# Gathering the late rows of B in two parts around A_down's, and converting A_down one unit later

## The chip, the cores and the metric

The kernel runs on one core of one Trainium2 chip. The metric is device time in microseconds (us) of one launch. A core has five engines that run side by side, each with its own instruction stream, and that meet only at semaphores: PE (TensorE, matrix products), ACT (ScalarE), DVE (VectorE), POOL (GpSimd) and SP (which only issues transfers here). Transfers between HBM and the on-chip memory are issued by SP, by ACT and by POOL. POOL is the only one that gathers rows by an index.

## What is computed

An FFN with silu gating and a low-rank adapter (LoRA) chosen per batch entry, then an int4-quantised linear layer and a residual. Shapes: x is 8 x 128 x 512, F is 1376, the adapter's rank is 16, and there are 16 adapters to choose from.

```python
def lora_add(base, inp, A, B):
    Ab = A[layer_idx][lora_indices]
    Bb = B[layer_idx][lora_indices]
    t = jnp.einsum('bri,bni->bnr', Ab, inp)
    return base + jnp.einsum('bor,bnr->bno', Bb, t) * SCALE
gate = lora_add(jnp.einsum('bnh,fh->bnf', x, W_gate), x, A_gate, B_gate)
up = lora_add(jnp.einsum('bnh,fh->bnf', x, W_up), x, A_up, B_up)
act = jax.nn.silu(gate) * up
down = lora_add(jnp.einsum('bnf,hf->bnh', act, W_down), act, A_down, B_down)
...
out = x + einsum('bsi,oi->bso', down, dequantised W) + bias
```

## The kernel before, in words

**Tiling.** F is cut into 11 tiles j = 0 to 10 of 128 rows (tile 1 is short, 96 rows), and the 1024 tokens into two halves h of 512. A pair of tile and half is a unit u, 22 in all: units 0 to 3 are tiles 0 and 1 (order 0,1 for the first half, 0,1 for the second), and from unit 4 on, unit u is tile u // 2 and half u % 2. Every float32 operand is split into a high part that a cast makes (ACT) and a low part, the difference (DVE). A product is then three products: high by high, high by low, low by high.

**A unit on PE.** `weights(u, g)` (line 728) makes 11 matmuls of 512 columns for gate and 11 for up. `adapters(u)` (lines 737 and 741) adds the product of B's rows of this tile (`b_stack`, 96 rows) with the projected tokens `t_stack`, and one last weight product for each. Gate and up lie in PSUM then. ACT makes `silu` from gate (line 388), DVE multiplies it with up into `actf` (line 533), ACT casts it to `act_hi` (line 393), DVE subtracts into `act_lo` (line 539). `project_act(u)` (lines 752 and 754) multiplies the activation with A_down's rows of the tile, `ad_st`, into a sum that runs over all tiles. The first such calls, for units 0 and 1, stand on PE right behind unit 5, and wait for `act_done` 4 (DVE's product of unit 3) and for `ad_loed` 1 (A_down's first half, split). Those of units 2, 3 and 4 stand behind unit 6, and from there on one follows each unit.

**The rows that depend on the indices.** POOL gathers them, one indirect DMA after the other, all through one helper (line 315): first A of gate and up (`a_nat`), then for each of the 4 pairs of batch entries B's rows of tiles 0 to 2 (`b_early`, 3 KB a row, 96 rows), then for each of the 8 batch entries A_down's rows (`ad_raw`, 704 bytes a row, 128 rows), then for each pair B's rows of tiles 3 to 10 (`b_late`, 8 KB a row), and last B_down's (`bd_nat`). B's parts land in `b_raw`. Each part has one semaphore, which counts all its gathers: no tile of B_late is free before all 4 gathers have landed.

**The order on ACT and DVE** is written out by hand. For B's tile j, `b_part(j)` is a cast on ACT (`b_hi`, line 365, 96 x 1024) that waits for the part's gathers, and an instruction on DVE (`b_stack`, line 498). From unit 2 on both engines run through the same list: for unit u the silu or product; then, with j = u // 2, `b_part(j + 2)` for an even u and `w_part(j + 2)` (the split of the weight tile, lines 359 and 491) for an odd one; then the cast or difference of the activation. At u = 2, at the end of that unit's list, stands the split of A_down: two casts on ACT (line 440) that wait for all 8 gathers of `ad_raw`, and two differences on DVE (line 614). So `b_part(3)`, the first that needs B's late rows, stands inside unit 2's list, ahead of A_down's split and of everything of unit 3.

**Weights.** SP loads the tiles of gate's and up's weights, 512 KB each (line 238). Tile 2's load is issued once B's early rows have landed, tiles 3 and 4 right behind it, and each later one when the slot it goes to has been split.

Of the kernel before, what the change touches and what calls it, by code (L numbers as in the profile page):

```python
# [12 lines left out]
P = 128  # L13
# [5 lines left out]
PAIRS = NB // 2  # L19
KT = H // P  # L20
FT = -(-F // P)
# [4 lines left out]
UNITS = 2 * FT  # L26
KL = 3 * Q
EARLY = 3
LORA_SCALE = 0.5
WARM_UPS = 9  # L30


def adaln_ffn(nc, x, x_t, idx, w_gu, a_gu, b_early, b_late, a_dn, b_dn, w_dn, w_tail, wq, zs, bias, out):
    x_flat = x.rearrange("b t h -> (b t) h")
    out_flat = out.rearrange("b t h -> (b t) h")

    with ExitStack() as ctx:
# [13 lines left out]
        def at(name, place, shape, dt=F32, plus=0):  # L51
            return nc.alloc_sbuf_tensor_at(name, shape, dt, offset=places[place] + plus)
# [21 lines left out]
        b_raw = at("b_raw", "act", [P, PAIRS, FT, 2 * P])  # L74
# [18 lines left out]
        rows = at("rows", "act", [P, PAIRS + 1], U32, small + 192)  # L93
# [53 lines left out]
        def sem(name):  # L147
            return ctx.enter_context(nc.semaphore(name))
# [3 lines left out]
        w_landed = [sem(f"w_landed{s}") for s in range(3)]  # L152
        idx_landed = sem("idx_landed")
        a_landed, ad_landed, bd_landed = sem("a_landed"), sem("ad_landed"), sem("bd_landed")
        b_landed = [sem("b_early_landed"), sem("b_late_landed")]
        wl_landed, bd_moved = sem("wl_landed"), sem("bd_moved")
        wd_landed = [sem(f"wd_landed{s}") for s in range(2)]
        wq_landed, bias_landed = sem("wq_landed"), sem("bias_landed")
# [47 lines left out]
        def of_half(ap, h):  # L206

            return ap[:, h * NB // 2:(h + 1) * NB // 2, :, :].rearrange("p b c r -> p c b r")
# [88 lines left out]
        @block.gpsimd  # L297
        def _(pool):
            nc.gpsimd.iota(ranks[:, :], pattern=[[0, 2], [1, R]], base=0, channel_multiplier=0,
                           allow_small_or_imprecise_dtypes=True).then_inc(cols_made, 1)  # L300
            nc.gpsimd.iota(pcol[:, :], pattern=[[0, 1]], base=0, channel_multiplier=1,
                           allow_small_or_imprecise_dtypes=True).then_inc(cols_made, 1)
            pool.wait_ge(mask_made, 1)
            nc.gpsimd.affine_select(out=mask[0:2 * Q, :], in_=mask[0:2 * Q, :], compare_op=ALU.is_ge, fill=0.0,
                                    base=0, pattern=[[-R, 4], [0, T]], channel_multiplier=1).then_inc(mask_made, 1)
            pool.wait_ge(mask_made, 2)
            nc.gpsimd.affine_select(out=mask[0:2 * Q, :], in_=mask[0:2 * Q, :], compare_op=ALU.is_ge, fill=0.0,
                                    base=R - 1, pattern=[[R, 4], [0, T]], channel_multiplier=-1
                                    ).then_inc(mask_made, 1)
            pool.wait_ge(ident_made, 1)  # L310
            nc.gpsimd.affine_select(out=ident[:, :], in_=ident[:, :], compare_op=ALU.not_equal, fill=1.0, base=0,
                                    pattern=[[-1, P]], channel_multiplier=1).then_inc(ident_made, 1)

            def gather(dst, table, at_row, landed):
                nc.gpsimd.indirect_dma_start(out=dst, out_offset=None, in_=table,  # L315
                                             in_offset=bass.IndirectOffsetOnAxis(ap=at_row, axis=0)
                                             ).then_inc(landed, 16)

            pool.wait_ge(rows_made, 2)
            gather(a_nat[:, :, :].rearrange("p c m -> p (c m)"), a_gu, rows[:, PAIRS:PAIRS + 1], a_landed)  # L320
            pool.wait_ge(x_landed[2 * KT - 1], 16)
            for p in range(PAIRS):
                gather(b_raw[0:KL, p, 0:EARLY, :].rearrange("p j m -> p (j m)"), b_early, rows[0:KL, p:p + 1],
                       b_landed[0])
            pool.wait_ge(ids_made, 2)
            for b in range(NB):
                gather(ad_raw[:, b, :, :].rearrange("p j r -> p (j r)"), a_dn, ids[:, b:b + 1], ad_landed)
            for p in range(PAIRS):
                gather(b_raw[0:KL, p, EARLY:FT, :].rearrange("p j m -> p (j m)"), b_late, rows[0:KL, p:p + 1],
                       b_landed[1])  # L330
            gather(bd_nat[:, :], b_dn, rows[:, PAIRS:PAIRS + 1], bd_landed)

            pool.wait_ge(wl_loed, 2)
            pool.wait_ge(wq_landed, 16)
            for k in range(KT):
                nc.gpsimd.tensor_copy(wq_val[:, k, :], wq_int[:, k, :]).then_inc(wq_floated, 1)  # L336
                pool.wait_ge(wq_floated, k + 1)
                pool.wait_ge(zs_landed[k % 2], 16 * (k // 2 + 1))
                nc.gpsimd.tensor_tensor(wq_val[:, k, :], wq_val[:, k, :], zs_in[k % 2][:, 0, :], ALU.subtract
                                        ).then_inc(wq_zeroed, 1)  # L340
                pool.wait_ge(wq_zeroed, k + 1)
                nc.gpsimd.tensor_tensor(wq_val[:, k, :], wq_val[:, k, :], zs_in[k % 2][:, 1, :], ALU.mult
                                        ).then_inc(wq_scaled, 1)
            pool.wait_ge(bias_landed, 16)
            for n in range(NB):
                pool.wait_ge(res_landed[n], 16)
                nc.gpsimd.tensor_tensor(res[:, n, :], res[:, n, :], bias_t[:, :], ALU.add).then_inc(biased, 1)  # L347

        @block.scalar
        def _(act):  # L350
# [4 lines left out]
            def w_part(j):  # L355
                act.wait_ge(w_landed[j % 3], 16 * ((j + 2) // 3))
                if j >= 3:
                    act.wait_ge(unit_done, 2 * (j - 1) if j > 3 else 3)
                nc.scalar.copy(w_hi[:, w_slot(j), :, :, :], w_raw[:, j % 3, :, :, :]).then_inc(w_hied, 1)

            def b_part(j):
                act.wait_ge(b_landed[j >= EARLY], PAIRS * 16)
                if j:
                    act.wait_ge(b_stacked, j)
                nc.scalar.copy(b_hi[0:KL, :, :], b_raw[0:KL, :, j, :]).then_inc(b_hied, 1)  # L365
# [17 lines left out]
            def silu_part(u):  # L383
                j, h, m = tile_of(u), half_of(u), rows_of(tile_of(u))
                act.wait_ge(gate_done, u + 1)
                if u >= 2:
                    act.wait_ge(act_done, u - 1)
                nc.scalar.activation(silu[0:m, u % 2, :], unit_ps[u][0][0:m, :], ACT.Silu).then_inc(silu_done, 1)  # L388
# [6 lines left out]
            def wd_part(t):  # L395
                act.wait_ge(wd_landed[t % 2], 16 * (t // 2 + 1))
                if t >= 2:
                    act.wait_ge(down_done, 2 * (t - 1))
                nc.scalar.copy(wd_hi[t % 2][:, :, :], wd_raw[t % 2][:, :, :]).then_inc(wd_hied, 1)
# [26 lines left out]
            for u in range(2, UNITS):  # L426
                j = u // 2
                silu_part(u)
                if j + 2 < FT:
                    if u % 2 == 0:  # L430
                        b_part(j + 2)
                    else:
                        w_part(j + 2)
                if u == 12:
                    wd_part(0)
                act_part(u)
                if u == 2:
                    act.wait_ge(ad_landed, NB * 16)
                    for h in range(2):
                        nc.scalar.copy(ad_st[:, h, :, 0, :, :], of_half(ad_raw, h)).then_inc(ad_hied, 1)  # L440
# [39 lines left out]
        def _(dve):  # L480
# [67 lines left out]
            nc.vector.memset(silu[:, 0, 0:P], 0.0).then_inc(scratch_set, 1)  # L548
            nc.vector.memset(mask[0:2 * Q, :], LORA_SCALE).then_inc(mask_made, 1)
            nc.vector.memset(ident[:, :], 0.0).then_inc(ident_made, 1)  # L550
# [47 lines left out]
            for u in range(2, UNITS):  # L598
                j = u // 2
                up_part(u)  # L600
                if j + 2 < FT:
                    if u % 2 == 0:
                        b_part(j + 2)
                    else:
                        w_part(j + 2)
                if u == 12:
                    wd_part(0)
                if u == 15:
                    dve.wait_ge(bd_moved, PAIRS * 16)
                act_part(u)  # L610
                if u == 2:
                    for h in range(2):
                        dve.wait_ge(ad_hied, h + 1)
                        nc.vector.tensor_tensor(ad_st[:, h, :, 1, :, :], of_half(ad_raw, h),
                                                ad_st[:, h, :, 0, :, :].bitcast(F32), SUB).then_inc(ad_loed, 1)
# [290 lines left out]
```

## Time and profile before

| | us |
|---|---|
| median of 3 runs | 247.24 (246.38 to 247.36) |
| profiled execution, its own time | 247.55 |
| span of its trace | 245.4 |
| PE busy | 232.7 (95% of the span) |
| DVE busy | 100.1 (41%) |
| ACT busy | 80.0 (33%) |
| POOL busy | 47.4 (19%) |

The span is the time from the first to the last instruction of the trace; 2.15 us of the profiled execution's own time lie outside it. Busy shares are means over the whole span. The row with PE's clock gives the clock that was granted in each of 40 slices of 6.1 us, in tenths of full speed (2.4 GHz; the other level is 1.2 GHz). In a timeline the first number of a row is the start of the first instruction in us from the start of the span, the second how long the row's instructions lasted together, and a bracket gives the idle time of the engine before it and what ended it. PE's instructions overlap: a matmul of 512 columns is listed with 0.39 us, but the next one starts about 0.23 us after it.

### The profile page before, as it was taken

How to read it: one execution, taken by the hardware profiler on the slowest of the kernel's cores; microseconds unless marked ns; L12 is line 12 of the kernel's file. 1: busy time of each engine (PE TensorE's matmuls, PEld its weight loads, DVE VectorE, ACT ScalarE, POOL GpSimd, SP SyncE). 2: the span in 40 equal slices, each digit the busy share in tenths (PEclk: the TensorE clock that was granted, in tenths of full speed). 3: DMA queues.
4: the chain of work that ended last, by engine and by line, in shares of the span. 5: the costliest groups of instructions: out<-in, count | busy, mean ns of one | idle time of the engine just before them, and what ended most of it. 6: DMA issues, size and time to landing. Idle time of an engine off the chain costs nothing.

```text
span 245.4 us, 2867 instructions
## 1 busy us (share of the span) xinstructions
PE 232.7 (95%) x1130; PEld 197.1 (80%) x1130; DVE 100.1 (41%) x138; ACT 80.0 (33%) x120; POOL 47.4 (19%) x47
## 2 busy tenths in 40 slices
PE   8999999049999999999999999999999999999995
PEld 7889988038888888888888888888888888888885
DVE  4974871195444444453333321168330711103222
ACT  5854760383333333533333111176300600000000
POOL 3487740000000000000000000001993000960000
PEclk9999999857999999999999999999999999999999
DMA  6968499419211020300000000077520002701232
GB/s 215 390 198 301 115 270 229 94 37 306 109 43 45 12 73 3 128 0 0 3 0 0 0 3 0 0 279 276 182 98 0 0 3 79 263 0 43 87 118 97
DMA packets 9164, 25.15 MB, mean 103 GB/s; under 512 B 1344, under 2 KB 2240, under 8 KB 8640
## 3 DMA queue, kind: packets, MB, share of 16 engines
q1 hardware_dynamic: 7408, 18.88, 22.0%
q0 software_dynamic: 1312, 5.83, 8.9%
q10 hardware_dynamic: 432, 0.27, 0.4%
q8 instruction: 9, 0.15, 0.2%
q14 instruction: 3, 0.02, 0.0%
HBM read 22.62 MB, written 2.10 MB: 101 GB/s over the span
## 4 chain that ended last, share of the span: by engine, by line
PE 78%; DMA 8%; POOL 7%; issue 2%; SPq 2%; DVE 2%; ACT 0%; DVEq 0%
PE gate_ps L728 17%; PE up_ps L728 16%; PE gate_ps L803 11%; PE up_ps L803 11%; DMA b_raw<-in_b_late,rows 6%; POOL ad_raw L315 4%; PE gate_ps L836 4%; POOL b_raw L315 3%; PE up_ps L836 3%; PE td_ps L752 2%; PE td_ps L754 2%; PE td_ps L836 2%; DMA x_raw<-in_x_t 2%; PE gate_ps L737 2%; PE up_ps L737 2%
## 5 line engine op out<-in xcount | busy, mean ns | idle before, releaser
L533 DVE TENSOR_TENSOR actf<-up_ps,silu 128x512 f32<-128x512 f32 (+1 forms) x21 | 14.5, 689 | 60.2 <-ACT silu L388 60.2
L388 ACT ACTIVATE silu<-gate_ps 128x512 f32<-128x512 f32 (+1 forms) x21 | 12.6, 598 | 70.5 <-PE gate_ps L741 70.3
L336 POOL CAST wq_val<-wq_int 128x512 f32<-128x512 int32 x4 | 4.9, 1226 | 136.4 <-DVE wl_lo L643 136.4
L728 PE MATMUL gate_ps<-xt_hi,w_hi 128*128 128x512 f32 x72 | 20.4, 406 | 0.0
L498 DVE SCALAR_TENSOR_TENSOR b_stack<-b_hi,lo_rows,b_raw 96x1024 fp32r<-96x1024 f32 x11 | 14.1, 1280 | 15.4 <-ACT b_hi L365 15.4
L728 PE MATMUL gate_ps<-xt_lo,w_hi 128*128 128x512 f32 x72 | 20.1, 402 | 0.0
L728 PE MATMUL up_ps<-xt_hi,w_hi 128*128 128x512 f32 x72 | 19.3, 389 | 0.0
L728 PE MATMUL up_ps<-xt_lo,w_hi 128*128 128x512 f32 x72 | 19.2, 389 | 0.0
L752 PE MATMUL td_ps<-act_hi,ad_st 128*128 128x512 f32 (+1 forms) x22 | 9.3, 422 | 8.9 <-DVE actf L533 8.9
L728 PEld LDWEIGHTS gate_ps<-xt_lo,w_hi 128*128 128x128 f32 x72 | 14.1, 196 | 3.2
L728 PEld LDWEIGHTS gate_ps<-xt_hi,w_hi 128*128 128x128 f32 x72 | 14.0, 196 | 3.2
L365 ACT CAST b_hi<-b_raw 96x1024 fp32r<-96x1024 f32 x11 | 11.5, 1041 | 15.6 <-DMA b_raw<-in_b_late,rows 10.9
L539 DVE TENSOR_TENSOR act_lo<-actf,act_hi 128x512 fp32r<-128x512 f32 (+1 forms) x22 | 14.9, 683 | 2.7 <-ACT act_hi L393 2.7
L728 PEld LDWEIGHTS up_ps<-xt_hi,w_hi 128*128 128x128 f32 x72 | 13.5, 188 | 2.8
L728 PEld LDWEIGHTS up_ps<-xt_lo,w_hi 128*128 128x128 f32 x72 | 13.5, 188 | 2.8
L393 ACT CAST act_hi<-actf 128x512 fp32r<-128x512 f32 (+1 forms) x22 | 13.6, 617 | 5.7 <-DVE actf L533 5.6
L728 PE MATMUL gate_ps<-xt_hi,w_lo 128*128 128x512 f32 x54 | 15.3, 392 | 0.0
L728 PE MATMUL up_ps<-xt_hi,w_lo 128*128 128x512 f32 x54 | 15.2, 389 | 0.0
L347 POOL TENSOR_TENSOR res<-res,bias_t 128x512 f32<-128x512 f32 x8 | 10.0, 1295 | 22.3 <-DMA res<-in_x 22.3
L728 PEld LDWEIGHTS gate_ps<-xt_hi,w_lo 128*128 128x128 f32 x54 | 10.4, 193 | 2.2
L752 PEld LDWEIGHTS td_ps<-act_hi,ad_st 128*128 128x128 f32 (+1 forms) x22 | 4.4, 202 | 9.5 <-DVE actf L533 9.3
L728 PEld LDWEIGHTS up_ps<-xt_hi,w_lo 128*128 128x128 f32 x54 | 10.1, 188 | 2.1
(162 smaller groups left out, 454.3 us busy)
## 6 DMA issues: line engine op xcount, KB each, us to landing
w_raw<-in_w_gu SPq DMA_DIRECT2D x10, 512.0 KB, 3.8
wd_raw<-in_w_dn SPq DMA_DIRECT2D x4, 640.0 KB, 4.6
x_raw<-in_x_t SPq DMA_DIRECT2D x8, 256.0 KB, 4.1
zs_in<-in_zs SPq DMA_DIRECT2D x4, 512.0 KB, 5.1
res<-in_x SPq DMA_DIRECT2D x8, 256.0 KB, 4.3
out_y<-res SPq DMA_DIRECT2D x7, 256.0 KB, 2.0
wq_int<-in_wq SPq DMA_DIRECT2D x1, 1024.0 KB, 5.3
wl_raw<-in_w_tail SPq DMA_DIRECT2D x4, 192.0 KB, 4.3
```

Source lines behind the costliest of these rows:

```text
L315: nc.gpsimd.indirect_dma_start(out=dst, out_offset=None, in_=table, in_offset=bass.IndirectOffsetOnAxis(ap=at_row, axis=0)).then_inc(lande ...
L347: nc.gpsimd.tensor_tensor(res[:, n, :], res[:, n, :], bias_t[:, :], ALU.add).then_inc(biased, 1)
L365: nc.scalar.copy(b_hi[0:KL, :, :], b_raw[0:KL, :, j, :]).then_inc(b_hied, 1)
L388: nc.scalar.activation(silu[0:m, u % 2, :], unit_ps[u][0][0:m, :], ACT.Silu).then_inc(silu_done, 1)
L393: nc.scalar.copy(toks(act_hi, j, h)[0:m], by_pair(actf[0:m, u % 2, :])).then_inc(act_hied, 1)
L498: nc.vector.scalar_tensor_tensor(out=b_stack[0:KL, :, j, :], in0=b_hi[0:KL, :, :].bitcast(F32), scalar=lo_rows[0:KL, 0:1], in1=b_raw[0:KL, ...
L533: nc.vector.tensor_tensor(actf[0:m, u % 2, :], unit_ps[u][1][0:m, :], silu[0:m, u % 2, :], ALU.mult).then_inc(act_done, 1)
L539: nc.vector.tensor_tensor(toks(act_lo, j, h)[0:m], by_pair(actf[0:m, u % 2, :]), toks(act_hi, j, h)[0:m].bitcast(F32), SUB).then_inc(act_l ...
L728: mm(ps[:, :], w[:, w_slot(j), k, g, :], v[:, k, cols_of(h)], start=n + k == 0, stop=False)
L752: mm(td_ps[h][:, :], w, toks(act_hi, j, h)[0:m], start=j == 0, stop=False, skip_group_check=True)
L803: mm(ps[:, :], w[s][:, i, :], toks(v, LONG[i], h), start=n + i == 0, stop=False)
L836: last = mm(ps[:, cols], v[:, t, n * P:(n + 1) * P], w[:, t, cols], start=c == 0, stop=c == 3 * KT - 1)
```

## The change

The table of B's rows of tiles 3 to 10 becomes two tables: `b_mid` with tiles 3 to 5 (3 KB a row, as `b_early`) and `b_late` with tiles 6 to 10 (5 KB a row). Both are cut on the host, outside the measured time. POOL gathers `b_mid` ahead of A_down's rows and `b_late` behind them, each with a semaphore of its own; `b_part(j)` waits for the one of its tile. The split of A_down moves on ACT and on DVE from the end of unit 2's list to the end of unit 3's. The computation is the same.

```diff
 EARLY = 3
+MID = 6
...
-        b_landed = [sem("b_early_landed"), sem("b_late_landed")]
+        b_landed = [sem("b_early_landed"), sem("b_mid_landed"), sem("b_late_landed")]
...
             for p in range(PAIRS):
                 gather(b_raw[0:KL, p, 0:EARLY, :].rearrange("p j m -> p (j m)"), b_early, rows[0:KL, p:p + 1],
                        b_landed[0])
+            for p in range(PAIRS):
+                gather(b_raw[0:KL, p, EARLY:MID, :].rearrange("p j m -> p (j m)"), b_mid, rows[0:KL, p:p + 1],
+                       b_landed[1])
             pool.wait_ge(ids_made, 2)
             for b in range(NB):
                 gather(ad_raw[:, b, :, :].rearrange("p j r -> p (j r)"), a_dn, ids[:, b:b + 1], ad_landed)
             for p in range(PAIRS):
-                gather(b_raw[0:KL, p, EARLY:FT, :].rearrange("p j m -> p (j m)"), b_late, rows[0:KL, p:p + 1],
-                       b_landed[1])
+                gather(b_raw[0:KL, p, MID:FT, :].rearrange("p j m -> p (j m)"), b_late, rows[0:KL, p:p + 1],
+                       b_landed[2])
...
             def b_part(j):
-                act.wait_ge(b_landed[j >= EARLY], PAIRS * 16)
+                act.wait_ge(b_landed[(j >= EARLY) + (j >= MID)], PAIRS * 16)
...
                 act_part(u)
-                if u == 2:
+                if u == 3:
                     act.wait_ge(ad_landed, NB * 16)
...
                 act_part(u)
-                if u == 2:
+                if u == 3:
                     for h in range(2):
                         dve.wait_ge(ad_hied, h + 1)
```

On POOL, between the gather of A of gate and up and that of B_down, the rows before were these (`rows` and `ids` are the lists of row numbers):

```order
L315 DMA a_nat<-in_a_gu,rows 128x1024
L315 DMA b_raw<-in_b_early,rows 96x768 x4
L315 DMA ad_raw<-in_a_dn,ids 128x176 x8
L315 DMA b_raw<-in_b_late,rows 96x2048 x4
L315 DMA bd_nat<-in_b_dn,rows 128x512
```

and now they are these:

```order
L316 DMA a_nat<-in_a_gu,rows 128x1024
L316 DMA b_raw<-in_b_early,rows 96x768 x4
L316 DMA b_raw<-in_b_mid,rows 96x768 x4
L316 DMA ad_raw<-in_a_dn,ids 128x176 x8
L316 DMA b_raw<-in_b_late,rows 96x1280 x4
L316 DMA bd_nat<-in_b_dn,rows 128x512
```

Four gathers are new, ahead of A_down's eight; the last four carry 1280 values a row and not 2048.

On DVE, from the product of unit 2 to that of unit 4, before (the product of unit 3 is the one that reads `td_ps`):

```order
L533 TENSOR_TENSOR actf<-up_ps,silu 128x512
L498 SCALAR_TENSOR_TENSOR b_stack<-b_hi,lo_rows,b_raw 96x4x256
L539 TENSOR_TENSOR act_lo<-actf,act_hi 128x2x256
L614 TENSOR_TENSOR ad_st<-ad_raw,ad_st 128x11x64 x2
L533 TENSOR_TENSOR actf<-td_ps,silu 96x512
L491 TENSOR_TENSOR w_lo<-w_raw,w_hi 128x1024
L539 TENSOR_TENSOR act_lo<-actf,act_hi 96x2x256
L533 TENSOR_TENSOR actf<-up_ps,silu 128x512
```

and now:

```order
L537 TENSOR_TENSOR actf<-up_ps,silu 128x512
L502 SCALAR_TENSOR_TENSOR b_stack<-b_hi,lo_rows,b_raw 96x4x256
L543 TENSOR_TENSOR act_lo<-actf,act_hi 128x2x256
L537 TENSOR_TENSOR actf<-td_ps,silu 96x512
L495 TENSOR_TENSOR w_lo<-w_raw,w_hi 128x1024
L543 TENSOR_TENSOR act_lo<-actf,act_hi 96x2x256
L618 TENSOR_TENSOR ad_st<-ad_raw,ad_st 128x11x64 x2
L537 TENSOR_TENSOR actf<-up_ps,silu 128x512
```

The two differences of A_down moved behind three instructions of unit 3. ACT's order changes in the same way.

## Rows read from the trace of the kernel before

**Rows 1.** The page: length of the trace, and PE's granted clock in 40 slices.

```profile
span 245.4 us, 2867 instructions
...
PEclk9999999857999999999999999999999999999999
```

**Rows 2.** Waits: engine, line, releaser: us in total, times, the longest.

```profile
ACT b_hi L365 <- DMA b_raw<-in_b_late,rows: 10.9, 1, 10.9
...
PE td_ps L752 <- DVE actf L533: 8.9, 1, 8.9
```

**Rows 3.** Timeline of PE, 20 to 75 us: start, length, what, idle before.

```profile
42.88 0.40 PE L741 MATMUL up_ps<-xt_hi,w_lo 128*128 128x512 f32 x1
52.23 0.80 PE L752 MATMUL td_ps<-act_hi,ad_st 128*128 128x512 f32 x1 [8.95 <-DVE actf L533]
...
58.35 1.08 PE L728 MATMUL up_ps<-xt_hi,w_hi 128*128 128x512 f32 x4
...
61.80 0.39 PE L752 MATMUL td_ps<-act_hi,ad_st 128*128 128x512 f32 x1
...
65.69 1.07 PE L728 MATMUL up_ps<-xt_hi,w_hi 128*128 128x512 f32 x4
```

**Rows 4.** Stretches: us, busy time by engine, then PE's clock, DMA share, GB/s.

```profile
43.30:52.20 8.90, 0.00 (x0) 0.00 (x0) 4.11 (x6) 4.35 (x6) 0.00 (x0) 0.74 0.26 60
52.20:58.40 6.20, 6.17 (x16) 4.90 (x17) 6.20 (x8) 4.71 (x7) 0.00 (x0) 0.55 0.65 208
```

**Rows 5.** Timeline of ACT, 8 to 75 us.

```profile
25.94 1.05 ACT L359 CAST w_hi<-w_raw 128x1024 fp32r<-128x1024 f32 x1
...
35.47 0.60 ACT L388 ACTIVATE silu<-gate_ps 128x512 f32<-128x512 f32 x1 [1.15 <-PE gate_ps L741]
47.01 1.04 ACT L365 CAST b_hi<-b_raw 96x1024 fp32r<-96x1024 f32 x1 [10.95 <-DMA b_raw<-in_b_late,rows]
47.96 0.61 ACT L393 CAST act_hi<-actf 128x512 fp32r<-128x512 f32 x1
48.48 1.45 ACT L440 CAST ad_st<-ad_raw 128x704 fp32r<-128x704 f32 x2
```

**Rows 6.** Timeline of DVE, 8 to 75 us.

```profile
19.78 1.28 DVE L498 SCALAR_TENSOR_TENSOR b_stack<-b_hi,lo_rows,b_raw 96x1024 fp32r<-96x1024 f32 x1 [1.96 <-ACT b_hi L365]
...
36.87 0.69 DVE L533 TENSOR_TENSOR actf<-up_ps,silu 128x512 f32<-128x512 f32 x1
48.09 1.28 DVE L498 SCALAR_TENSOR_TENSOR b_stack<-b_hi,lo_rows,b_raw 96x1024 fp32r<-96x1024 f32 x1 [10.53 <-ACT b_hi L365]
49.29 0.68 DVE L539 TENSOR_TENSOR act_lo<-actf,act_hi 128x512 fp32r<-128x512 f32 x1
49.89 1.68 DVE L614 TENSOR_TENSOR ad_st<-ad_raw,ad_st 128x704 fp32r<-128x704 f32 x2
51.50 0.68 DVE L533 TENSOR_TENSOR actf<-td_ps,silu 96x512 f32<-96x512 f32 x1
52.10 1.21 DVE L491 TENSOR_TENSOR w_lo<-w_raw,w_hi 128x1024 fp32r<-128x1024 f32 x1
```

**Rows 7.** Timeline of POOL: the gathers, 0 to 60 us.

```profile
15.92 1.40 POOL L315 DMA_INDIRECT ad_raw<-in_a_dn,ids  x1 [0.30 <-issue]
...
20.13 1.75 POOL L315 DMA_INDIRECT ad_raw<-in_a_dn,ids  x1 [0.30 <-issue]
...
31.89 1.17 POOL L315 DMA_INDIRECT b_raw<-in_b_late,rows  x1 [0.30 <-issue]
```

**Rows 8.** Transfers of 19.2:19.5, 18.6:18.8, 29:31, 33:34: count, KB, us to landing.

```profile
ad_raw<-in_a_dn,ids POOLq DMA_INDIRECT x1, 5.7
...
w_raw<-in_w_gu SPq DMA_DIRECT2D x1, 512.0 KB, 3.3
...
w_raw<-in_w_gu SPq DMA_DIRECT2D x1, 512.0 KB, 11.3
...
b_raw<-in_b_late,rows POOLq DMA_INDIRECT x1, 15.1
```

More of the change, by code:

```diff
@@ L28, with adaln_ffn @@
 EARLY = 3
+MID = 6
 LORA_SCALE = 0.5
 WARM_UPS = 9
-def adaln_ffn(nc, x, x_t, idx, w_gu, a_gu, b_early, b_late, a_dn, b_dn, w_dn, w_tail, wq, zs, bias, out):
+def adaln_ffn(nc, x, x_t, idx, w_gu, a_gu, b_early, b_mid, b_late, a_dn, b_dn, w_dn, w_tail, wq, zs, bias, out):
     x_flat = x.rearrange("b t h -> (b t) h")
@@ L886 @@
         'b_early': b_gu[:, :, :EARLY].reshape(-1, EARLY * 2 * P),
-        'b_late': b_gu[:, :, EARLY:].reshape(-1, (FT - EARLY) * 2 * P),
+        'b_mid': b_gu[:, :, EARLY:MID].reshape(-1, (MID - EARLY) * 2 * P),
+        'b_late': b_gu[:, :, MID:].reshape(-1, (FT - MID) * 2 * P),
         'a_dn': a_dn.reshape(-1, FT * R),
```

## The prediction

> **What bounds the kernel now.** I read the page first, then the waits, then PE's timeline, then those of the engines behind the one wait that matters. PE is at work almost all the time. The row of its clock dips at one place only, the slices from 43 to 61 us [rows 1]. The waits say why: PE waits once for long, 8.9 us, and ACT once for a transfer, 10.9 us for B's late rows [rows 2]. PE's timeline puts its wait at the first `project_act`, behind unit 5 [rows 3]. When PE comes back at 52.23 us it runs slow: the granted clock was 0.74 over the idle stretch and 0.55, nearly the 1.2 GHz level, from 52.2 to 58.4 [rows 4].
>
> The wait is one chain. B's late rows land at 46.99 us (the last gather was issued at 31.89 and took 15.1) [rows 7, 8]. ACT stands idle until then in front of `b_hi` of tile 3; behind it come DVE's `b_stack`, unit 2's activation, A_down's split, and only then unit 3's product, which ends at 52.18 [rows 5, 6]. PE needs that product and A_down's split, and none of what it waits for needs B's tiles 3 to 10 itself: they only stand ahead in ACT's and DVE's lists. From landing to PE's restart: 52.23 - 46.99 = 5.24 us.
>
> **What the wait costs, clock included.** I take the time from the last matmul of unit 5, start 42.88, to the first up matmul of unit 6, start 58.35: 15.47 us [rows 3]. Undisturbed, there would be one matmul step, then 4 matmuls of `project_act` and 11 of gate. The step comes from one unit later: from 61.80 to 65.69 there are 6 and 11 such matmuls, 3.89 / 17 = 0.229 us each [rows 3]. So 16 x 0.229 = 3.66 us, and the loss is 15.47 - 3.66 = **11.8 us**: 9.1 of standing still and 2.7 of the slow clock behind it. This is the most that the change can take away there.
>
> **Part 1, four gathers more, ahead of A_down's.** POOL's gathers go back to back, with 0.30 us between them. The slots stay where they are in time: A_down's 8 gathers and the first 4 of B's late rows held the 12 slots that start at 15.92, ..., 20.13 (the fourth), ..., 31.89 (the twelfth) [rows 7]. Now `b_mid` has the first four and A_down the other eight. The four new ones do cost POOL time, since the rest of the queue is about 5 us later (the first four slots, 15.92 to 21.88 and 0.30), but no compute waits on POOL before the late stage.
>
> - `b_mid`, last issue 20.13. The transfer of that slot took 5.7 or less before; the worst gather of the trace took 15.1 [rows 8]. It lands between 25 and 35.2 us. ACT asks for it when unit 2's silu is done, near 36.0 [rows 5]. Covered even at the worst row: cost nothing. That is why I expect the 10.9 us wait of ACT to vanish whole.
> - `ad_raw`, last issue 31.89, landing at 37.6 by the 5.7 row and at 47.0 by the 15.1 row. I take the 5.7: it is the slowest of the small A_down gathers, taken while two weight loads were landing, and in the new place only one is under way. The 15.1 belongs to gathers of 8 KB rows that queue behind one another.
> - `b_late`, now five tiles of eight, issued some 5 us later. By 15.1 us from an issue near 37 it lands by about 52. Tile 6 is asked for in unit 8's list, when PE is near 63 (below): covered. B_down's gather stands behind it; SP waits for that ahead of the load of weight tile 7, which is used after 80. Covered too, by some 20 us.
>
> **Part 2, the order of ACT and DVE.** With B's rows there, I walk both lists from where the trace leaves them. The next instruction starts some 0.08 us before the listed end of the one ahead [rows 6], and hand-overs between engines cost about 0.04. DVE: product of unit 2 at 36.87 (as before), `b_stack` of tile 3 from 37.48, `act_lo` 38.68, product of unit 3 from 39.28 to 39.96, `w_lo` of tile 3 39.88, `act_lo` 41.01, then A_down's halves, of 0.88 each, at 41.61 and 42.42. ACT is ahead: `b_hi` 35.96, `act_hi` 37.6, silu of unit 3 38.1, `w_hi` of tile 3 38.6, `act_hi` 40.0, A_down's casts from 40.5. A_down's first half is split at **42.5**, and the product of unit 3 is there at 39.96.
>
> PE is ready for `project_act` at 42.88 + 0.23 = 43.11. So the slack is 0.6 us, small but there, and the wait goes to nothing. For A_down's landing: from the start of its first cast to PE it takes 0.77 + 0.04 + 0.88 + 0.04 = 1.73 us, so it may land as late as 41.3, 3.7 us after the 37.6 above.
>
> What is late next? Behind the two calls PE makes unit 6. Its weights were split at 41.1 (`w_lo`), its B at 38.8. The second half of A_down (43.3) is asked for at about 50. Unit 7 needs the product of unit 4 (43.9), unit 8 the weights of tile 4 (about 47.4), and PE gets there at 51.5 and 57.9 (a unit is 26 steps' worth, 5.9 us, and a `project_act` 0.47). After this wait the trace shows PE waiting for nothing else, and what follows keeps its distances: all of it moves up by 11.8 us. The A_down split one unit later costs nothing of its own: ahead of it DVE has 2.3 us of unit 3 more, which lie in PE's unit 5.
>
> **Part 3, what the earlier gathers meet.** Weight tile 2 was issued at 18.69 us and landed 3.3 later, near 22.0; ACT takes it at 25.94 [rows 5, 8]. Now the last two gathers of `b_mid`, 0.6 MB, are under way at the same time, where 0.2 MB of A_down's were. The nearest row of a weight load beside gathers of B is that of tile 5: 11.3 us [rows 8], but against 3.1 MB of them. From 3.3 to 11.3, I take about 5, landing near 24: still ahead of 25.94. Cost nothing; at 11.3 it would land at 30.0. ACT's list slips by 4.1 then. PE, which needs `b_stack` of tile 2 in unit 4, has a little in hand there, for which I allow 0.9: a loss of 3.2 us, 4.1 at the most.
>
> A row against the change: the gather at 20.13 took 1.75 us, where the one at 31.89 took 1.17. DVE's `b_stack` ran from 19.78 to 21.06, and the gather ended 0.8 us behind it, as if it had begun then [rows 6, 7]. The one at 15.92 is long in the same way. This kernel's gathers are thus held up by some of DVE's instructions, up to one instruction each. The Trainium skill, SBUF — State Buffer, section "Who interferes with whom", states the rule: a DVE instruction with two SBUF inputs contends with a GpSimd instruction that reads SBUF, and `b_stack` is such a one. By that rule more of the later gathers could be caught, and the sum would be rival 2's; with the slots as the trace has them it stays as below.
>
> **The sum.** 247.55 - 11.8 = 235.75 us for a profiled execution, whose own time stands 0.3 above the median of the runs; by the median it would be 235.4. I say **235.7 us**.
>
> **The rivals.**
>
> 1. *The weights of tile 2 come late.* For it: the 11.3 row, and one set of transfer engines for both. Against it: the backlog is a fifth of that one. It gives up to 235.75 + 3.2 = 239.0. The Trainium skill, DMA: Bandwidth & Descriptors, section "Issuing engines are not separate DMA queues", has the transfers of all issuers run on the same 16 engines and interleave, which by itself asks for some slip. Chance 0.12.
> 2. *A_down's rows come late, and PE waits for them at the same place.* If all 12 slots were as long as the longest, 1.75 + 0.30 us, the last would be issued 11 slots on, at 15.92 + 22.6 = 38.5, land at 44.2 by the 5.7 row, and PE would start at 45.9, 2.8 us late: 238.6, and up to 241.3 with the whole 2.7 of the clock. With the slots as they are and the landing at 15.1, PE would start at 48.7: 241.3 to 244.0. For it: the held-up gathers. Against it: twelve such slots in a row would take 24.6 us, and they took 17.1 (15.92 to 33.06) with the same instructions of DVE beside them as now. Chance 0.13, most of it below 239.
> 3. *Slower than before.* Both ends of rival 2 together: the last gather issued at 38.5 and landing 15.1 later, at 53.6. PE would start at 55.3, 12.2 us late where it now is 9.1: 250.7. It decides from a landing at 52.23 - 1.73 = 50.5 us on, 13 us later than I expect. Chance 0.02.
> 4. *The lists of ACT and DVE are slower than I walked them.* The 0.6 us of slack go, and PE waits 0.5 to 2 us for A_down's split: 236.2 to 238. Chance 0.07.
> 5. *It doesn't do what it says*: ACT waits for something else in front of `b_hi`, since B's new table lands no earlier. Time as before, 247. Chance 0.01.
>
> **How the numbers follow.** The forecast, 235.0 to 236.4, has 0.65. The range reaches from 234.8 to 239.0: it takes in rivals 1 and 4, and the milder half of 2. Left out are the rest of 2, and 3 and 5. A measurement of this kernel can tell 0.5% (1.2 us) from no change: below 246.0 is faster, and only 3 and 5 are not. Faster 0.96, same 0.015, slower 0.025.
>
> **What would show each step.** Right: ACT has no wait for a transfer in front of `b_hi` of tile 3, and the cast starts near 36; the twelfth of the slots still starts near 31.9, and holds A_down; A_down's casts start near 40.5; PE's `project_act` of unit 0 starts at 43.1 with no idle time; the clock row has no dip; PE's first up matmul of unit 6 starts near 46.5. Wrong: an idle time of PE in units 4 or 5 with `w_hi` of tile 2 or `b_stack` as releaser (rival 1), or at `project_act` with A_down's transfer behind it (rivals 2 and 3) or without one (rival 4). I would be off the other way only if PE had other losses in the stretch from 43 to 58 us than those I counted.

## The result, and the profile after

The changed kernel takes 235.61 us (median of 6 runs, 235.42 to 237.04), the kernel before 246.97 (6 runs, 245.65 to 247.36). The ratio is 0.956, interval 0.953 to 0.959. In a second comparison, on another occasion, it was 236.17 us (6 runs, 235.22 to 237.83), ratio 0.960 (0.956 to 0.964). The profiled execution took 235.42 us, its span 233.2. In two of the experiments below (all of B first; tile 3 alone in the middle) the executions fell into a shorter and a longer group, with the clock at 1.00 or 0.99 in the mean; their traces are of the longer one.

The page, which answers to [rows 1]: the dip of the clock between 43 and 61 us is gone.

```profile
span 233.2 us, 2871 instructions
...
PEclk9999999999999999999999999999999999999999
```

PE's timeline of the changed kernel, behind unit 5, answers to [rows 3]:

```profile
42.53 0.40 PE L745 MATMUL up_ps<-xt_hi,w_lo 128*128 128x512 f32 x1
42.76 0.39 PE L756 MATMUL td_ps<-act_hi,ad_st 128*128 128x512 f32 x1
...
46.20 1.07 PE L732 MATMUL up_ps<-xt_hi,w_hi 128*128 128x512 f32 x4
```

There is no bracket on the second row: the 8.95 us of idle time are gone. From the last matmul of unit 5 to the first up matmul of unit 6 it is 46.20 - 42.53 = 3.67 us, where it was 15.47: 11.80 less. The two profiled executions differ by 247.55 - 235.42 = 12.13. The other 0.33 us were there already by 42.5 us, where PE is 0.35 ahead: its first matmuls of 512 columns stand 0.23 to 0.31 us apart here, and 0.43 to 0.56 in the profile of before, at a place that the change doesn't touch.

ACT's and DVE's timelines of the changed kernel [rows 5, 6]: B of tile 3, A_down's two casts, and the weights of tile 2; then A_down's two differences.

```profile
25.90 1.05 ACT L363 CAST w_hi<-w_raw 128x1024 fp32r<-128x1024 f32 x1
...
35.61 1.04 ACT L369 CAST b_hi<-b_raw 96x1024 fp32r<-96x1024 f32 x1
...
40.22 1.46 ACT L444 CAST ad_st<-ad_raw 128x704 fp32r<-128x704 f32 x2
```

```profile
41.31 1.68 DVE L618 TENSOR_TENSOR ad_st<-ad_raw,ad_st 128x704 fp32r<-128x704 f32 x2
```

B of tile 3 is cast at 35.61 with no wait ahead of it (before: 47.01, after 10.95 of idle time). A_down's first half is split at 41.31 + 0.88 = 42.19, and PE asks for it at 42.76: 0.57 us of slack.

POOL's gathers and the landings of the changed kernel [rows 7, 8]: the third of B's early gathers, the last of the middle ones, the last of A_down's; then their landings in us after issue, of weight tile 2 (issued at 20.25), of the last middle gather and of A_down's last.

```profile
13.75 2.16 POOL L316 DMA_INDIRECT b_raw<-in_b_early,rows  x1 [0.30 <-issue]
...
21.54 1.87 POOL L316 DMA_INDIRECT b_raw<-in_b_mid,rows  x1 [0.30 <-issue]
...
33.12 0.95 POOL L316 DMA_INDIRECT ad_raw<-in_a_dn,ids  x1 [0.30 <-issue]
```

```profile
w_raw<-in_w_gu SPq DMA_DIRECT2D x1, 512.0 KB, 5.5
...
b_raw<-in_b_mid,rows POOLq DMA_INDIRECT x1, 9.7
...
ad_raw<-in_a_dn,ids POOLq DMA_INDIRECT x1, 2.6
```

B's middle rows land at 31.2, 4.4 us ahead of their use, and A_down's at 35.7, 4.5 ahead. The weights of tile 2 land at 25.75, and ACT takes them at 25.90: nothing left there.

### The profile page after: what moved, and what is told of

Read it like the earlier page. It is cut to its first block, busy times and chain, and to the rows that moved or that the text cites. A ratio compares the mean times of both kernels' runs of the same rounds, so it can differ in the third digit from the quotient of the medians.

```text
span 233.2 us, 2871 instructions
## 1 busy us (share of the span) xinstructions
PE 229.2 (98%) x1130; PEld 194.4 (83%) x1130; DVE 100.1 (43%) x138; ACT 79.7 (34%) x120; POOL 55.4 (24%) x51
## 4 chain that ended last, share of the span: by engine, by line
PE 97%; DMA 1%; ACT 0%; DVE 0%; issue 0%
PE gate_ps L732 19%; PE up_ps L732 19%; PE gate_ps L807 11%; PE up_ps L807 11%; PE gate_ps L840 4%; PE up_ps L840 3%; PE td_ps L717 2%; PE td_ps L840 2%; PE gate_ps L741 2%; PE td_ps L756 2%; PE td_ps L758 2%; PE up_ps L741 2%; PE up_ps L745 2%; PE gate_ps L745 2%; DMA x_raw<-in_x_t 1%; PE gate_ps L717 1%
## 5 line engine op out<-in xcount | busy, mean ns | idle before, releaser
L732 PE MATMUL gate_ps<-xt_hi,w_hi 128*128 128x512 f32 x72 | 19.6, 393 | 0.0
L732 PE MATMUL gate_ps<-xt_lo,w_hi 128*128 128x512 f32 x72 | 19.3, 389 | 0.0
L732 PE MATMUL up_ps<-xt_hi,w_hi 128*128 128x512 f32 x72 | 19.2, 389 | 0.0
L732 PE MATMUL up_ps<-xt_lo,w_hi 128*128 128x512 f32 x72 | 19.2, 389 | 0.0
L732 PEld LDWEIGHTS gate_ps<-xt_lo,w_hi 128*128 128x128 f32 x72 | 13.5, 188 | 3.0
L732 PEld LDWEIGHTS gate_ps<-xt_hi,w_hi 128*128 128x128 f32 x72 | 13.5, 188 | 3.0
L495 DVE TENSOR_TENSOR w_lo<-w_raw,w_hi 128x1024 fp32r<-128x1024 f32 x9 | 11.0, 1221 | 1.7 <-ACT w_hi L363 1.7
L640 DVE TENSOR_TENSOR dt_lo<-up_ps,dt_hi 128x512 fp32r<-128x512 f32 x4 | 2.8, 692 | 20.8 <-ACT dt_hi L460 20.8
```

Source lines behind the costliest of these rows:

```text
L495: nc.vector.tensor_tensor(w_lo[:, w_slot(j), :, :, :], w_raw[:, j % 3, :, :, :], w_hi[:, w_slot(j), :, :, :].bitcast(F32), SUB).then_inc(w ...
L732: mm(ps[:, :], w[:, w_slot(j), k, g, :], v[:, k, cols_of(h)], start=n + k == 0, stop=False)
```

## The experiments

### The split alone, the move alone

The split alone is the changed kernel with this edit in both lists, ACT's and DVE's:

```diff
-                if u == 3:
+                if u == 2:
```

> The gathers as in the changed kernel, but A_down's split left at the end of unit 2's list. Theory 1 (the earlier landing of B's tiles 3 to 5 does it all): A_down's rows landed near 35.7 us in the changed kernel and ACT comes to their cast near 37.9, so nobody waits; A_down's split is done near 41, the product of unit 3 near 41.5, PE is ready at 42.8. 235.6 us, no idle time on PE behind unit 5, ratio to the kernel before 0.955. Theory 2 (the move is needed as well, since A_down's rows come too late for unit 2's list): PE waits 1 us or more at its first product with A_down, 237 or more.

236.1 us (4 runs, 235.68 to 236.88), ratio 0.957 (0.952 to 0.962). PE has no idle time behind unit 5. The split brings the whole gain; the move isn't needed for it. (No run takes the split itself apart: a middle part with a semaphore of its own, but gathered behind A_down's rows, was not tried.) ACT waited 1.5 us for weight tile 2, which landed 7.1 us after its issue, and PE idled 0.49 in unit 4.

The kernel before with the opposite edit (`u == 2` to `u == 3`):

> The kernel before, its gathers unchanged, with A_down's split moved from unit 2's list to unit 3's. Theory 1 (the wait is for B's late rows, landing at 47 us, and all that stands behind): the product of unit 3 comes earlier and A_down's split later; walking the lists from 47.0, its first half is done near 53.1 instead of 51, and PE restarts at 53.1 instead of 52.2: 247.9, ratio 1.004. Theory 2 (the place of A_down's split is part of the gain): some us faster than the kernel before.

247.69 us (10 runs, 246.28 to 249.21) against 246.37, ratio 1.005 (1.001 to 1.008). Theory 1: without the split the move gains nothing, and costs about 1 us, since it puts more work of ACT and DVE between B's landing and PE's restart. In its trace PE idles for 10.8 us and restarts at 53.84, 6.19 behind the start of `b_hi` of tile 3 (47.65); before it was 5.22 (52.23 - 47.01). So 0.97 us are the move's, and the other 0.64 of the later restart a later landing.

### What the slow clock cost

```diff
+FILL = 36
...
                 if u == 5:
+                    pe.wait_ge(act_done, 3)
+                    for _ in range(FILL):
+                        mm(gate_ps[2][:, :], xt_hi[:, 0, 0:P], xt_hi[:, 0, cols_of(0)], start=True, stop=True)
                     pe.wait_ge(act_done, 4)
```

> The kernel before, with 36 matmuls of 512 columns more behind unit 5, ahead of the first product with A_down, into a free bank; their result is not used. They take 36 x 0.229 = 8.2 us, inside the wait of 9.1. Theory 1 (2.7 of the 11.8 us are the slow clock that follows PE's standing still): PE restarts at 52.2 as before but at full speed, clock row without a dip, 247.0 - 2.7 = 244.3. Theory 2 (the slow stretch from 52 to 58 us has another cause, such as the transfers that run then): 247.0.

244.1 us (4 runs, 243.25 to 244.85) against 246.37, ratio 0.989 (0.984 to 0.994). PE's timeline, with the filling on its first row, and the stretch from 52.2 us:

```profile
42.87 8.35 PE L787 MATMUL gate_ps<-xt_hi 128*128 128x512 f32 x36
52.17 0.50 PE L753 MATMUL td_ps<-act_hi,ad_st 128*128 128x512 f32 x1 [0.95 <-DVE actf L534]
...
55.72 1.07 PE L729 MATMUL up_ps<-xt_hi,w_hi 128*128 128x512 f32 x4
```

```profile
52.20:58.40 6.20, 6.20 (x28) 5.15 (x29) 6.20 (x8) 4.68 (x7) 0.00 (x0) 1.00 0.67 213
```

PE restarts when it did before (52.17 and 52.23), and reaches unit 6's up matmuls at 55.72 and not 58.35: 2.6 us (the medians differ by 2.3). The granted clock is 1.00 where it was 0.55 [rows 4], beside the same transfers (213 and 208 GB/s). Theory 1: the slow stretch came from the standing still; beside the same transfers, but with PE at work until shortly before, it isn't there.

### A_down's rows last

```diff
+            for p in range(PAIRS):
+                gather(b_raw[0:KL, p, MID:FT, :]..., b_late, rows[0:KL, p:p + 1], b_landed[2])
             pool.wait_ge(ids_made, 2)
             for b in range(NB):
                 gather(ad_raw[:, b, :, :]..., a_dn, ids[:, b:b + 1], ad_landed)
-            for p in range(PAIRS):
-                gather(b_raw[0:KL, p, MID:FT, :]..., b_late, rows[0:KL, p:p + 1], b_landed[2])
```

> The changed kernel, but with all of B's rows ahead of A_down's: early, mid, late, then A_down's 8 gathers. Theory 1 (rival 2 of the prediction: A_down's rows late): the last A_down gather is issued near 40 us behind 2 MB of B's rows, lands near 46 to 48; PE's restart is 1.73 us behind the landing, so it waits 5 to 7 us, and the clock costs up to 2.7 more: 241 to 245. Theory 2 (A_down's small gathers don't queue behind B's): landing near 42, 1 us of waiting, 236.6. In both, if weight tile 2 (landed at 25.75 us in the changed kernel, taken at 25.90) comes later beside more of B's rows, ACT shows a wait for it.

237.29 to 241.26 us (4 runs). The two shorter ones, 237.29 and 239.01, give the ratio 0.966 (0.959 to 0.973); the profiled execution took 240.9. ACT at A_down's casts, and PE at its first product with them and at unit 6's up matmuls:

```profile
44.73 1.46 ACT L444 CAST ad_st<-ad_raw 128x704 fp32r<-128x704 f32 x2 [2.18 <-DMA ad_raw<-in_a_dn,ids]
```

```profile
46.53 0.47 PE L756 MATMUL td_ps<-act_hi,ad_st 128*128 128x512 f32 x1 [1.74 <-issue]
...
51.63 1.09 PE L732 MATMUL up_ps<-xt_hi,w_hi 128*128 128x512 f32 x4
```

The mechanism is rival 2's, and the step from landing to PE is 1.80 us, as worked out (1.73). The landing is 44.7, between the two expectations. The price is about twice the wait: the last matmul of unit 5 starts at 44.39, so to 51.63 it is 7.24 us where the changed kernel has 3.67. Of these 3.57 us more, 1.9 are standing still and 1.7 the clock, which was 0.69 from 46.5 to 52.0. The small rows are held up behind B's: the A_down gather issued at 30.91 took 10.9 us, that at 36.59 took 6.9, the last, at 39.95, 4.8. They don't land strictly in the order of issue, though: that of 30.91 was there at 41.8, and B's late part, issued by 28.43, at 42.8 (14.4 after that), sooner than I had reckoned. ACT also waited 1.86 us for weight tile 2, and PE, idle for 0.4 and 0.5 us on the way, came to the end of unit 5 at 44.39 and not at 42.53.

### How much of B must be early

```diff
-MID = 6
+MID = 5
```

> The changed kernel with tiles 3 and 4 in the middle part and 5 to 10 in the late one. Tile 5's cast on ACT is asked for near 50 us, and its result is needed by PE from 70 on. Theory 1 (only what PE waits for soon must land soon): no new wait of PE; 0.4 MB less lies beside weight tile 2, which lands up to 1 us earlier: 235.6 or up to 0.5 less. Theory 2 (each B tile that goes back to the late part brings back some of the wait): 237 or more.

235.3 us (4 runs, 235.09 to 235.5), ratio 0.953 (0.949 to 0.957). ACT waits 1.5 us for the late part in front of tile 5, PE not at all: theory 1. With `MID = 4`:

> The changed kernel with tile 3 alone in the middle part and 4 to 10 in the late one (2.75 MB). Tile 4's cast stands in unit 4's list on ACT, which came to it at 42.1 us in the changed kernel. The late part lands near 50 to 51 by the rate of some 213 GB/s that the rows of before show. Theory 1 (the place in the list decides): ACT waits about 8 us there, unit 4's activation is ready near 53.4, where PE asks for it at 50.8: PE waits 2 to 3 us, 238 to 239.5. Theory 2 (PE needs tile 4's B only in unit 8, near 63, so nothing is lost): 235.6.

```profile
ACT b_hi L369 <- DMA b_raw<-in_b_late,rows: 10.3, 1, 10.3
...
PE td_ps L756 <- ACT act_hi L397: 3.3, 1, 3.3
```

The waits of its trace are theory 1's, with ACT waiting until 52.88, 2 us longer than I had said, and this execution took 243.35 us. More than the 3.3 us of waiting were lost: the clock was 0.54 from 58 to 62 us. But the other four executions took 235.43 to 237.27 (ratio 0.957, 0.952 to 0.962), as theory 2 had it. One execution more:

> Tile 3 alone in the middle part, for an undisturbed profile: three of the four undisturbed times of the first comparison lay between 235.4 and 236.2, where 238 to 239.5 was expected. Theory 1 (the late part landed earlier than 50 us in those): ACT waits at tile 4's cast for less than 8 us, until 48.5 or sooner, and PE waits 1 us or less. Theory 2 (ACT's wait is as long, but PE doesn't need what stands behind): ACT waits 8 us or more and PE doesn't.

It took 242.58, with ACT waiting 10.4 us until 52.63, PE 3.6 in front of unit 4's product with A_down. It is like the one at 243.35, and says nothing on the four at 235 to 237, which the two theories were about. What made the late rows harmless in the four shorter executions stays open. What the traces show is the danger: ACT's list is in order, and a cast that PE needs only in unit 8 holds up unit 4's activation.

### The weights of tile 2

In the changed kernel SP issues them once B's early rows have landed. Issued right behind tile 1:

```diff
+            load_w(2)
             sp.wait_ge(b_landed[0], PAIRS * 16)
-            load_w(2)
```

> The changed kernel with one line moved: SP issues the load of weight tile 2 right behind that of tile 1, ahead of its wait for B's early rows. In the run with the split alone ACT waited 1.5 us for this tile and PE lost 0.5. Theory 1 (the middle gathers push this load to where ACT needs it): ACT has no wait for it, the time is 235.1 to 235.6 and spreads less. Theory 2 (in the changed kernel it is in time anyway, and now it holds up B's early rows): 235.6 to 237, with a longer wait of ACT for the early rows.

237.32 us (4 runs, 236.82 to 237.8), ratio 0.961 (0.957 to 0.966). ACT has no wait for this tile, and one of 2.5 us for B's early rows, shorter than the 4.5 of the changed kernel; and still it is slower:

```profile
15.24 1.06 PE L701 MATMUL td_ps<-ident,a_nat 128*128 128x128 f32 x8 [1.55 <-DMA a_nat<-in_a_gu,rows]
```

Neither theory had this: the load now lies beside A's gather, which landed 8.7 us after its issue (6.6 in the changed kernel), and PE waits 1.55 us for that. Next, side by side, the changed kernel again, `MID = 5` again, and `MID = 5` with tile 2's load behind A's landing.

> The changed kernel itself, for a comparison on one chip with the next two. Both theories: 235.4 to 236.2, no wait of PE behind unit 5. Its weight tile 2 landed 5.5 us after its issue in the first profile, 0.15 us before ACT took it; the run with the split alone had the same transfers and it landed 7.1 after, 1.5 us too late. Theory 1 (rival 1 of the prediction is live, at a small price): some runs lose up to 1 us there and the spread is wide on the slow side. Theory 2: that was a trait of that run, the spread is narrow.

236.17 us (6 runs, 235.22 to 237.83). Its trace has the wait. ACT:

```profile
27.12 1.05 ACT L363 CAST w_hi<-w_raw 128x1024 fp32r<-128x1024 f32 x1 [1.69 <-DMA w_raw<-in_w_gu]
```

and PE, in unit 4:

```profile
36.62 0.50 PE L741 MATMUL gate_ps<-t_stack,b_stack 96*128 96x256 f32 x2 [0.47 <-DVE b_stack L502]
```

The load was issued at 19.73 and took 7.4 us. Theory 1: rival 1 is live, at 0.5 us.

> Middle part of tiles 3 and 4 only, again. Theory 1 (it is 0.3 us faster by less data beside weight tile 2, which landed 4.5 us after its issue): median 0.2 to 0.5 under the changed kernel of this call, less spread. Theory 2 (the 0.3 of the first comparison was scatter between chips): within 0.1.

235.75 us (5 runs, 235.41 to 236.36), ratio 0.958 (0.956 to 0.960), where the changed kernel beside it has 0.960 (0.956 to 0.964). Twice the median was 0.3 to 0.4 us lower, and the slowest of 9 runs was 236.36, where that of the changed kernel's 12 was 237.83. It is ahead in both pairs, but the intervals overlap: not shown.

```diff
-            sp.wait_ge(b_landed[0], PAIRS * 16)
+            sp.wait_ge(a_landed, 16)
             load_w(2)
+            sp.wait_ge(b_landed[0], PAIRS * 16)
```

> Middle part of tiles 3 and 4, and SP issues the load of weight tile 2 once A's gather has landed (13 us) and not once B's early rows have (20.3). Moved ahead of both, it held up A's gather by 2 us and PE by 1.5. Theory 1 (B's early rows have slack enough): tile 2 lands near 18, ACT never waits for it, PE doesn't wait for A; 235.0 to 235.4. Theory 2 (it now holds up B's early rows, and with them the projected tokens' casts on ACT): they land 1 to 2 us later, 235.5 to 236.5.

236.16 us (5 runs, 235.9 to 236.44), ratio 0.959 (0.957 to 0.962). Theory 2: ACT waits 5.3 us for B's early rows, and PE 0.53 at unit 0's adapters for the casts behind them. A's gather, B's early rows and this load share what can be moved until 26 us; in each of the traces where one of them came late, PE paid 0.5 to 1.5 us. With `MID = 5` and the load where it was, PE paid nothing in either trace.

### What holds a gather up

```diff
-                nc.vector.tensor_tensor(w_cols(sh_lo[h]), for_pairs(w_raw[:, SHORT, :, :, :]),
-                                        w_cols(sh_hi[h]).bitcast(F32), SUB).then_inc(sh_loed, 1)
+                nc.vector.memset(w_cols(sh_lo[h]).bitcast(F32), 0.0).then_inc(sh_loed, 1)
```

> The changed kernel with DVE's two differences for tile 1's weights (1.7 us each, both inputs in the on-chip memory, 13.4 to 16.8 us) replaced by two memsets of the same output. The low part of tile 1's weights is left out of the computation. In the four runs so far the third and fourth of B's early gathers took 2.16 to 2.48 and 1.37 us there. Theory 1 (a DVE instruction with two inputs in that memory holds a gather's issue until it ends): both fall to 0.91 to 0.95, and the rest of POOL's queue comes 1.7 to 2 us earlier. Theory 2 (DVE's being busy, or the transfers, make them long): they stay above 1.3 as long as DVE is busy beside them.

POOL, the third and fourth of B's early gathers, and DVE's memsets beside them:

```profile
13.65 0.91 POOL L316 DMA_INDIRECT b_raw<-in_b_early,rows  x1 [0.30 <-issue]
14.86 0.91 POOL L316 DMA_INDIRECT b_raw<-in_b_early,rows  x1 [0.31 <-issue]
```

```profile
14.10 1.34 DVE L508 MEMSET sh_lo<- 128x1536 f32 x1 [2.11 <-ACT sh_hi L373]
15.71 1.34 DVE L508 MEMSET sh_lo<- 128x1536 f32 x1 [0.27 <-issue]
```

Theory 1: both gathers fall to 0.91, with a memset running beside the second; the rest of the queue is 1.8 us earlier. The two differences, with two inputs in the on-chip memory, had held them; DVE's being busy alone does not. Nor does any input there: in the changed kernel the gather at 30.54 took 0.94 beside DVE's line 521, which reads `td_ps` from PSUM and the mask from the on-chip memory. The single time, 235.54 us, is that of the changed kernel.

How long a hold can be is seen in the changed kernel's trace, at a gather of the late part and DVE's instructions beside it:

```profile
37.66 2.18 POOL L316 DMA_INDIRECT b_raw<-in_b_late,rows  x1 [0.30 <-issue]
```

```profile
37.18 1.27 DVE L502 SCALAR_TENSOR_TENSOR b_stack<-b_hi,lo_rows,b_raw 96x1024 fp32r<-96x1024 f32 x1
38.38 0.68 DVE L543 TENSOR_TENSOR act_lo<-actf,act_hi 128x512 fp32r<-128x512 f32 x1
```

It began beside the first and ended at 39.84, 0.8 us behind the end of the second (39.06). The longest is in the run of the split alone:

```profile
39.45 3.80 POOL L316 DMA_INDIRECT b_raw<-in_b_late,rows  x1 [0.30 <-issue]
```

There `b_stack` (38.99), `act_lo` (40.18) and A_down's two differences (40.79 to 42.47) follow one another without a gap, and the gather ended at 43.25, 0.8 us behind the last. It isn't always so: the one at 13.75 in the changed kernel waited for the first of the two differences beside it alone.

## Why the prediction was right, point by point

- **The chain and its end.** Right. ACT's wait is gone whole, PE's too, and the lists ran as walked, 0.3 us ahead all along, which is PE's head start: A_down's casts from 40.22 (worked out: 40.5), its first half split at 42.19 (42.5), 0.57 us of slack (0.6).
- **The 11.8 us.** Measured 11.80. The filled wait gives the split: 2.6 us for the clock (term: 2.7).
- **Part 1, the slots of POOL.** This step failed, at a small price. I said they stay where they are in time and are held up by one DVE instruction at most. The twelfth began at 33.12 and not 31.89. The third of B's early gathers took 2.16, in other runs up to 2.48: it began behind the start of the first of DVE's two differences of 1.7 us (13.36 us) and waited for its end; in the profile of before a gather began there just ahead of it and took 0.91. A few tenths of a microsecond at the head of the queue decide which it is. The kernel before shows the long gather too, in the runs of the move (2.18) and of the filled wait (2.48). And where such instructions follow without a gap, a gather can wait for several. The landing was still early (35.7 where I had 37.6), since A_down's last gather took 2.6 us and not 5.7: two misses that ran against each other. The rest of the queue was further behind than I had said, too. The slots that I named for "about 5 us" come to 6.3, and B's last late gather was issued at 40.14, 8.3 us later than before; it landed 9.0 after that, and nothing waited for it.
- **Part 3, the weights of tile 2.** The weakest step: "landing near 24, cost nothing". They landed at 25.75 and at 27.1 in the two profiles of the changed kernel; that the first came 0.15 us in time is luck. Two terms were too low: the issue, which waits for B's early rows, came up to 1.6 us later by the held gathers, and the transfer took 5.5 and 7.4 us and not 5. In the move and filled-wait runs, without the middle gathers, it took 3.3 from an equally late issue, so 2 to 4 us of it are the middle gathers' doing. It goes with their size: 3.2 and 3.3 us in the two traces with tile 3 alone in the middle part, 4.5 and 5.0 in the two with tiles 3 and 4. The price on PE is 0 to 0.5 us, inside the range; rival 1's 3.2 was never seen.
- **Rivals 2 to 5.** Rival 2's mechanism came up when A_down was put last, at 3.6 us on PE, half of it the clock. Rival 3 was not near: the landing needs to be at 50.5 and never was above 44.7. Rivals 4 and 5 were seen in no trace.
- **The change's second half.** I called the move of A_down's split free. It is, and it is also not needed: the split alone has no wait there.

The Trainium skill (SBUF — State Buffer, "Who interferes with whom") has a DVE instruction with two inputs in SBUF contend with a GpSimd instruction that reads SBUF, as the gathers do for their row numbers. The memset run agrees, 2.16 to 2.48 us against 0.91. By the rows at 37.66 and 39.45 it can be worth more than the one instruction that I had allowed.

## What to carry to other kernels

When an engine waits for a transfer, ask whether the work it was released for was itself needed soon. Here nothing that PE waited for used the late rows; they stood ahead in an in-order list, behind one semaphore for eight tiles. Cutting the transfer by time of use, with the first part ahead of the queue, took away the wait and the slow clock behind it. Then look at what shares the transfer engines at the new place: the next transfer in need had 3.9 us in hand before, and had nothing afterwards.

## What I had not expected of the hardware

- A gather whose issue meets DVE instructions with two inputs in the on-chip memory ends 0.8 us behind them, and can be held across several in a row: 2.18 us across two, 3.80 across four. Held by one of 1.7 us it took 2.16 to 2.48, and 0.91 with memsets in their place.
- Small gathers are held up behind large ones that were issued ahead: 704-byte rows took 10.9 us from issue behind 2 MB of B's rows, and 2.6 us ahead of them.
- A wait of PE of 1.9 us cost 1.7 us more by the clock (0.69 over the 5.5 us behind it), one of 9.1 us cost 2.7.
- The same 512 KB load took 3.3 us from issue without the middle gathers, and 5.5, 7.1 and 7.4 in three traces with the same gathers beside it.
